# Serial chain with its fillers dealt out anew; points of tile 1 made inside it, those of tile t+2 beside tile t

## Chip, cores and metric

One Trainium2 chip. The kernel runs on its eight NeuronCores, one image of the batch on each, and the cores exchange nothing. A core has five engines with queues of their own: TensorE (PE; its weight loads are shown apart, as PEld), VectorE (DVE), ScalarE (ACT), GpSimd (POOL) and SyncE (SP, which issues most DMAs here). They wait for each other by semaphores. The metric is the device time of the slowest core, in microseconds (us), as the median of several runs.

## What is computed

`x` has 8 images of 128 channels and 128 x 128 pixels. Two layers follow each other: linear attention over the pixels, and a 3 x 3 convolution, each on a group-normalised input and with a residual.

```python
def _gn(v, G=32, eps=1e-5):            # per image and group of 4 channels
    ...
def _L0_conv_ref(x, w_qkv, w_out, b_out):
    qkv = jnp.einsum('bchw,oc->bohw', x, w_qkv)
    q, k, v = (qkv[:, 0], qkv[:, 1], qkv[:, 2])        # 4 heads of 32
    k = jax.nn.softmax(k, axis=-1)                     # over the pixels
    context = jnp.einsum('bhdn,bhen->bhde', k, v)
    out = jnp.einsum('bhde,bhdn->bhen', context, q)
    return jnp.einsum('bchw,oc->bohw', out, w_out) + b_out[None, :, None, None]
...
x = x + _L0_conv_ref(_gn(x), L0_conv_w_qkv, L0_conv_w_out, L0_conv_b_out)
x = x + _L1_conv_ref(_gn(x), L1_conv_weight)           # 3 x 3, padding 1
return x
```

## The kernel before

Since layer 0 is linear in its query, its output is a 128 x 128 matrix A times x plus an offset, once the attention's context is known. The kernel never forms layer 0's output: it folds A and the second normalisation into the convolution's weights and convolves x itself. The stages on each core:

1. **Head** (to about 38 us): x is loaded in 16 blocks; PE turns blocks and sums the second moments of x into `cov_ps`, for the second normalisation.
2. **Keys** (41 to 115 us): per block, PE makes the keys, DVE and ACT the exponentials, PE turns them and adds up the context (`gram`). DVE and POOL make the *points* beside it. A 3 x 3 convolution is done here by a transform along the rows: of every four output rows, six linear combinations of input rows ("points", one per *unit*) are formed, each is convolved along the width by three columns of taps, and the six products are put together again.
3. **The serial chain** (115 to 123.5 us): `chain(0)` to `chain(5)` on PE and `fold(0)` to `fold(6)` on DVE alternate on small matrices: context, value and output weights, head mask, query weights, then A (`a_full` and `a_rows`) and the statistics of the new x. Each `chain(n)` waits for `chain_in`, each `fold(n)` for `chain_out`. After `fold(6)` POOL raises the variance to the power -0.5 (`rstd1`, L1076), ACT scales A by it (`a_dev`, L717) and PE multiplies it into the taps: `compose(u)` (L511 to L514), one per unit. ACT takes each composed weight out as `wc_hi` (L722), DVE the rest as `wc_lo` (L926). While a link waits, PE runs *fillers*: products that belong elsewhere, or identity products without use (`keep_clock`, L370). Useful ones are the moments of two tail blocks (`split_tail`, L440, 8 products each, the last of which completes `cov_ps`), and the part of the middle taps that A alone determines (`compose_centre`, L470).
4. **The convolution** (125 us to the end): 8 tiles of 16 rows, the last in two halves (`PIECES`), six units each. A `unit(k)` is nine products of 128 x 512 into one bank of PSUM: for three columns high weight x high points, high x low, low x high. High and low are two parts of a number, each short enough for the fast product. `high(t, pair)` on ACT (L634) makes the high points of two units of tile t into `win_hi[t % 2]`, `low(t, pair)` on DVE (L840) the low ones into `win_lo`. `unit` waits for `win_lo_ready`, and in tile 0 for `weights_low` of its own unit. ACT and DVE put the products together (`take_far`, `far_sums`, `take_near`, `near_sums`, `spread_sums`, `last_products`), SP stores them.

Compose 0, 1 and 2 stand ahead of unit 0, compose 3, 4 and 5 ahead of units 1, 2 and 3. Behind unit 1 come the *tap columns* (`tap_columns`, L524, L526): products of one column that give the image's edges their share of the offset; DVE makes `edges` of them, for which `take_near` waits. An fp32 product shows as two instructions in the trace, one of the convolution as one.

All orders are written out by hand. The points of tiles 0, 5, 6 and 7 come from POOL (`take_points`), for which ACT scales at three places per tile (`SCALED_BESIDE` lists those places, three to a piece); tile 5 on POOL begins behind `rstd1`. `win_hi` and `win_lo` of tile 1 lie where the tail blocks' parts lie, so that they wait for `cov_done`.

## Time and profile before

| | us |
|---|---|
| time, median of 3 runs | 239.03 (238.99 to 239.14) |
| the profiled execution's own time | 239.18 |
| its slowest core (core 3), first to last instruction | 237.4 |
| spans of the eight cores | 234.3 to 237.4 |
| busy on core 3: PE, DVE, ACT, POOL | 227.6, 186.9, 114.5, 86.4 |

The profile is of one execution. Its page shows core 3, the slowest; the trace has the other cores too. "Busy" on PE means that a product was under way, not that PE ran at its peak, so that the tables are read with the granted clock: TensorE runs at 1.0 (2.4 GHz) or 0.5 (1.2 GHz). A row of the timeline gives start and duration in us from the span's start, the line of the code, and in brackets the engine's idle time before it and who ended it.

### The profile page before, as it was taken

How to read it: one execution, taken by the hardware profiler on the slowest of the kernel's cores; microseconds unless marked ns; L12 is line 12 of the kernel's file. 1: busy time of each engine (PE TensorE's matmuls, PEld its weight loads, DVE VectorE, ACT ScalarE, POOL GpSimd, SP SyncE). 2: the span in 40 equal slices, each digit the busy share in tenths (PEclk: the TensorE clock that was granted, in tenths of full speed). 3: DMA queues.
4: the chain of work that ended last, by engine and by line, in shares of the span. 5: the costliest groups of instructions: out<-in, count | busy, mean ns of one | idle time of the engine just before them, and what ended most of it. 6: DMA issues, size and time to landing. Idle time of an engine off the chain costs nothing.

```text
span 237.4 us, 3575 instructions; the slowest of 8 cores (234.3 to 237.4 us)
## 1 busy us (share of the span) xinstructions
PE 227.6 (96%) x1346; PEld 189.1 (80%) x1346; DVE 186.9 (79%) x264; ACT 114.5 (48%) x195; POOL 86.4 (36%) x56
## 2 busy tenths in 40 slices
PE   5789999899999999999999999999999999999994
PEld 5679999468778778779998877877878777777993
DVE  0689991789989989885533069999999999999754
ACT  2465761366766448748013073926373454433221
POOL 1198664000000000000039300596999999800000
PEclk9799999999999999999999799999999999999998
DMA  5999995013253253340000000403104040404242
GB/s 150 255 321 322 306 315 194 0 50 132 90 154 115 91 163 104 103 164 3 1 0 3 0 0 0 181 0 133 44 0 179 1 177 0 171 8 178 105 163 88
DMA packets 8321, 26.51 MB, mean 112 GB/s; under 512 B 1008, under 2 KB 3056, under 8 KB 7408
## 3 DMA queue, kind: packets, MB, share of 16 engines
q1 hardware_dynamic: 8160, 26.22, 32.9%
q8 instruction: 11, 0.18, 0.3%
q10 hardware_dynamic: 144, 0.07, 0.1%
q14 instruction: 6, 0.05, 0.1%
HBM read 17.89 MB, written 8.39 MB: 111 GB/s over the span
## 4 chain that ended last, share of the span: by engine, by line
PE 87%; DMA 5%; issue 2%; DVE 2%; SPq 1%; ACT 1%; POOL 0%; DVEq 0%; POOLq 0%; ACTq 0%
PE psum L549 15%; PE psum L550 15%; PE psum L551 15%; PE psum L424 12%; PE psum L397 11%; PE psum L409 6%; DMA x_all<-in_x 5%; PE psum L361 4%; PE psum L352 3%; PE psum L364 2%; DVE x_stats L750 1%; SPq L308 1%; PE psum L511 1%; PE psum L440 1%; PE psum L524 1%
## 5 line engine op out<-in xcount | busy, mean ns | idle before, releaser
L549 PE MATMUL psum<-win_hi,wc_hi 128*128 128x512 f32 (+1 forms) x162 | 61.7, 381 | 0.0
L550 PE MATMUL psum<-win_lo,wc_hi 128*128 128x512 f32 (+1 forms) x162 | 61.0, 376 | 0.0
L551 PE MATMUL psum<-win_hi,wc_lo 128*128 128x512 f32 (+1 forms) x162 | 60.8, 376 | 0.0
L840 DVE TENSOR_TENSOR win_lo<-points,win_hi 128x1024 fp32r<-128x1024 f32 x24 | 37.0, 1543 | 0.1
L549 PEld LDWEIGHTS psum<-win_hi,wc_hi 128*128 128x128 f32 x162 | 30.8, 190 | 6.7 <-DVE win_lo L840 0.3
L551 PEld LDWEIGHTS psum<-win_hi,wc_lo 128*128 128x128 f32 x162 | 30.9, 191 | 6.1
L550 PEld LDWEIGHTS psum<-win_lo,wc_hi 128*128 128x128 f32 x162 | 30.8, 190 | 6.1
L424 PE MATMUL psum<-space 128*128 128x129 f32 x256 | 31.2, 274 | 0.0
L397 PE MATMUL psum<-x_all,wk_now 128*128 128x512 f32 x64 | 29.9, 593 | 0.0
L424 PEld LDWEIGHTS psum<-space 128*128 128x128 f32 x256 | 29.8, 191 | 0.0
L1073 POOL MEMSET win_hi<- 128x48 f32 x2 | 0.3, 164 | 77.9 <-PE psum L440 55.9
L621 ACT ACTIVATE space<-psum 128x512 f32<-128x512 f32 x32 | 17.4, 594 | 22.6 <-PE psum L409 22.6
L779 DVE TENSOR_SCALAR_CACHE_REDUCE space<-psum,neg_max 128x1024 f32<-128x1024 f32 x16 | 20.5, 1283 | 9.5 <-PE psum L397 9.5
L750 DVE BATCH_NORM_STATS2 x_stats<-x_all 128x6 f32<-128x512 f32 x32 | 20.1, 681 | 9.8 <-DMA x_all<-in_x 9.7
L634 ACT ACTIVATE win_hi<-points 128x1024 fp32r<-128x1024 f32 x24 | 25.4, 1064 | 3.2 <-POOL points L1061 3.2
L409 PEld LDWEIGHTS psum<-ident,space 128*128 128x128 f32 x128 | 14.7, 141 | 9.7 <-issue 6.9
L611 ACT ACTIVATE space<-psum,neg_max 128x1024 f32<-128x1024 f32 x16 | 17.9, 1118 | 5.2 <-DVE space L779 5.2
L352 PE MATMUL psum<-ident,x_all 128*128 128x128 f32 x104 | 15.1, 292 | 4.1 <-DMA ident<-in_identity 2.5
L694 ACT ACTIVATE far_sb<-psum 128x512 f32<-128x512 f32 (+1 forms) x9 | 4.9, 548 | 28.7 <-PE psum L551 28.7
L409 PE MATMUL psum<-ident,space 128*128 128x128 f32 x128 | 16.8, 274 | 0.9 <-ACT space L611 0.8
L397 PEld LDWEIGHTS psum<-x_all,wk_now 128*128 128x128 f32 x64 | 11.0, 190 | 8.1 <-issue 8.1
L352 PEld LDWEIGHTS psum<-ident,x_all 128*128 128x128 f32 x104 | 12.5, 150 | 5.5 <-DMA ident<-in_identity 2.7
(155 smaller groups left out, 358.1 us busy)
## 6 DMA issues: line engine op xcount, KB each, us to landing
space<-in_x_turned SPq DMA_DIRECT2D x16, 516.0 KB, 3.3
x_all<-in_x SPq DMA_DIRECT2D x15, 512.0 KB, 14.1
out<-stage SPq DMA_DIRECT2D x7, 1024.0 KB, 4.0
x_all<-in_x SPq DMA_DIRECT2D x2, 256.0 KB, 20.1
out<-stage SPq DMA_DIRECT2D x1, 512.0 KB, 2.6
out<-stage SPq DMA_DIRECT2D x1, 256.0 KB, 2.2
out<-stage SPq DMA_DIRECT2D x2, 128.0 KB, 2.1
base<-in_w_top SPq DMA_DIRECT2D x1, 192.0 KB, 11.0
```

Source lines behind the costliest of these rows:

```text
L352: last = pe.transpose(head_bank(b)[:, i, :], block_of(b)[:, i * 128:(i + 1) * 128], ident[:, :])
L397: last = pe.matmul(place, wk_now[:, :], block_of(b)[:, half], start=True, stop=True)
L409: last = pe.transpose(et_banks[h][:, i * 128:(i + 1) * 128], e_block[:, b % 2, at:at + 128], ident[:, :])
L424: last = pe.matmul(gram_ps, et[:, b % 2, n, :], xt[:, b % TURNED, n, :], start=(n == 0), stop=(n == 2 * SUB - 1))
L549: pe.matmul(place, w_hi, hi, start=(c == 0), stop=False)
L550: pe.matmul(place, w_hi, lo, start=False, stop=False)
L551: last = pe.matmul(place, w_lo, hi, start=False, stop=(c == KSIZE - 1))
L611: act.activation(e_block[:, b % 2, :], key_ps[b % 2], ACT.Exp, bias=neg_max[:, b + 1:b + 2], scale=-1.0).then_inc(exp_ready, 1)
L634: act.activation(inner(pair_of(win_hi[t % 2], pair)), pair_of(points_of(t), pair), ACT.Identity).then_inc(win_hi_ready, 1)
L750: last = dve.bn_stats(x_stats[:, 6 * j:6 * j + 6], block_of(b)[:, h * HALF:(h + 1) * HALF])
L779: dve.tensor_scalar(e_block[:, b % 2, :], key_ps[b % 2], 1.0, neg_max[:, b:b + 1], ALU.mult, ALU.min, accum_out=neg_max[:, b + 1:b + 2]).t ...
L840: dve.tensor_tensor(lo, pair_of(points_of(t), pair), hi.bitcast(f32), ALU.subtract).then_inc(win_lo_ready, 1)
```

## The change

On PE, in the chain: the 16 products of the tail blocks, 8 behind `chain(0)` and 8 behind `chain(1)`, are dealt out as 5, 4 and 7 behind `chain(0)`, `chain(1)` and `chain(2)`. The identity products behind `chain(2)` go, those ahead of the composes are four instead of six, and of the four `compose_centre` two move behind `chain(5)`. On DVE: `second`, for which `cov_done` must be there, is made behind `fold(3)`'s copy instead of ahead of it; the sum of `form` is taken by the multiplying instruction itself instead of a reduction of its own, and `offset_eps` moves behind it.

Behind the chain: ACT makes tile 1's `high(1, 0)` and `high(1, 1)` ahead of `a_dev`, and DVE `low(1, 0)` straight behind `fold(6)`. In the convolution, `high` and `low` of tile t+2 take the places of those of tile t+1, later within the tile, since they wait for the units that still read that window. `unit` does its six products with high weights first and waits for its low weights only then. Banks of the units are shifted by one, so that a unit doesn't write into the bank of its own composed weight. Compose 2 moves behind unit 0, each further one a unit later. The tap columns are made in three pieces, behind units 0, 1 and 2. The places at which ACT scales for POOL's tiles come earlier.

```diff
+TAIL_LINKS = ((0, 5), (5, 9), (9, 16))
+TAPS_AFTER = {0: (0, 3), 1: (3, 6), 2: (6, 9)}
-WARM_LINKS = (2, 3, 4)
+WARM_LINKS = (3, 4)
-SCALED_BESIDE = ((-1, 3, 4), (6, 8, 9), (11, 14, 15))
+SCALED_BESIDE = ((-1, 0, 1), (3, 4, 6), (8, 9, 11))
-WARM_FIRST, WARM_KEYS, WARM_LINK, WARM_CHAIN = 8, 3, 3, 6
+WARM_FIRST, WARM_KEYS, WARM_LINK, WARM_CHAIN = 8, 3, 3, 4
...
-            return psum[:, (FIRST_BANK + k) % BANKS, :]
+            return psum[:, (FIRST_BANK - 1 + k) % BANKS, :]
...
                 if t == 0:
-                    pe.wait_ge(weights_low, i + 1)
+                    pe.wait_ge(weights_high, i + 1)
...
-                    pe.matmul(place, w_hi, hi, start=(c == 0), stop=False)
-                    pe.matmul(place, w_hi, lo, start=False, stop=False)
-                    last = pe.matmul(place, w_lo, hi, start=False, stop=(c == KSIZE - 1))
+                    pe.matmul(place, wc_hi[:, i, w], hi, start=(c == 0), stop=False)
+                    pe.matmul(place, wc_hi[:, i, w], lo, start=False, stop=False)
+                if t == 0:
+                    pe.wait_ge(weights_low, i + 1)
+                for c in range(KSIZE):
...
+                    last = pe.matmul(place, wc_lo[:, i, w], win_hi[t % 2][:, i, quads, dx:dx + WIDTH], start=False, stop=(c == KSIZE - 1))
...
+            high(1, 0)
+            high(1, 1)
             act.wait_ge(rows_taken, 1)
             act.wait_ge(rstd1_ready, 1)
             act.activation(a_dev[:, :], a_rows[:, :], ACT.Identity, scale=rstd1[:, 0:1]).then_inc(a_dev_ready, 1)
...
-                    then(form_ready, 1, dve.scalar_tensor_tensor(out=form[:, :], in0=form_ps, scalar=1.0 / PIXELS,
-                                                                 in1=a_rows[:, :], op0=ALU.mult, op1=ALU.mult))
-                    then(form_summed, 1, dve.reduce_sum(form_sum[:, :], form[:, :], axis=mybir.AxisListType.X))
+                    dve.scalar_tensor_tensor(out=form[:, :], in0=form_ps, scalar=1.0 / PIXELS, in1=a_rows[:, :],
+                                             op0=ALU.mult, op1=ALU.mult, accum_out=form_sum[:, :]).then_inc(form_summed, 1)
...
-            for u in range(UNITS):
-                weight_low(u)
-            edge_tables()
+            low(1, 0)
+            weight_low(0)
+            weight_low(1)
+            low(1, 1)
+            low(1, 2)
+            weight_low(2)
...
-                ahead = t + 1 < TILES
-                if ahead:
-                    low(t + 1, 0)
+                ahead = t + 2 < TILES
                 far_sums(p)
                 if ahead:
-                    low(t + 1, 1)
+                    low(t + 2, 0)
+                if p == 0:
+                    weight_low(3)
+                    edge_tables()
+                    weight_low(4)
                 near_sums(p)
+                if p == 0:
+                    weight_low(5)
```

What this does to the order of the instructions is shown at three places. First PE, from the fillers behind `chain(0)` to `chain(3)`; `tail_parts` are the tail blocks' products, `ident` the identity products. Before:

```order
L440 MATMUL psum<-tail_parts_57 128x256 [waits tail_low]
L440 MATMUL psum<-tail_parts_57 128x256 x7
L479 MATMUL psum<-dve_sums,wv_sb 128x128 [waits chain_weights_loaded,chain_in]
L440 MATMUL psum<-tail_parts_57 128x256 [waits tail_low]
L440 MATMUL psum<-tail_parts_57 128x256 x7
L481 MATMUL psum<-wo_sb,dve_sums 128x128 [waits chain_in]
L370 MATMUL psum<-ident 128x128 x3
L484 MATMUL psum<-dve_sums,wq_now 128x128 [waits chain_in]
```

Now:

```order
L445 MATMUL psum<-tail_parts_57 128x256 [waits tail_low]
L445 MATMUL psum<-tail_parts_57 128x256 x4
L484 MATMUL psum<-dve_sums,wv_sb 128x128 [waits chain_weights_loaded,chain_in]
L445 MATMUL psum<-tail_parts_57 128x256 x3
L445 MATMUL psum<-tail_parts_57 128x256 [waits tail_low]
L486 MATMUL psum<-wo_sb,dve_sums 128x128 [waits chain_in]
L445 MATMUL psum<-tail_parts_57 128x256 x7
L489 MATMUL psum<-dve_sums,wq_now 128x128 [waits chain_in]
```

The eight and eight are five, four and seven, and the identity products between `chain(2)` and `chain(3)` are gone. The second of the two blocks starts in the middle of the pieces and has its wait there.

Second DVE, from `fold(6)` on. Before:

```order
L916 COPY x1_group<-psum 128x1 [waits chain_out]
L917 SCALAR_TENSOR_TENSOR var1_eps<-x1_group,psum 128x1 [waits group_taken]
L919 TENSOR_TENSOR x1_bias<-x1_offset,x1_group 128x1
L926 TENSOR_TENSOR wc_lo_59<-psum,wc_hi_58 128x384 [waits weights_high] x6
L932 TENSOR_TENSOR tap_sums<-psum,tap_factor 128x9 [waits constants_set,taps_done]
L933 TENSOR_TENSOR edges<-tap_sums 128x3 [waits tap_sums_ready]
L934 TENSOR_TENSOR edges<-tap_sums 128x3
```

Now:

```order
L940 COPY x1_group<-psum 128x1 [waits chain_out]
L941 SCALAR_TENSOR_TENSOR var1_eps<-x1_group,psum 128x1 [waits group_taken]
L943 TENSOR_TENSOR x1_bias<-x1_offset,x1_group 128x1
L866 TENSOR_TENSOR win_lo1_56<-points,win_hi1_54 128x8x128 [waits win_hi_ready]
L950 TENSOR_TENSOR wc_lo_59<-psum,wc_hi_58 128x384 [waits weights_high] x2
L866 TENSOR_TENSOR win_lo1_56<-points,win_hi1_54 128x8x128 [waits win_hi_ready] x2
L950 TENSOR_TENSOR wc_lo_59<-psum,wc_hi_58 128x384 [waits weights_high]
L978 TENSOR_TENSOR far_sum_63<-far_sb_60,psum 128x4x128 [waits far_taken,unit_done]
L979 SCALAR_TENSOR_TENSOR far_sum_63<-psum,far2_sb_61 128x4x128
L866 TENSOR_TENSOR win_lo0_55<-points,win_hi0_53 128x8x128 [waits win_hi_ready]
L950 TENSOR_TENSOR wc_lo_59<-psum,wc_hi_58 128x384 [waits weights_high]
```

The low weights (`wc_lo`) no longer follow each other: tile 1's low points (`win_lo1`) stand ahead of and between them, and the first of tile 2 (`win_lo0`) ahead of the low weight of unit 3.

Third PE around the tap columns (`offset_dev` with `base`). Before, behind unit 1:

```order
L549 MATMUL psum<-win_hi0_53,wc_hi_58 128x512
L550 MATMUL psum<-win_lo0_55,wc_hi_58 128x512
L551 MATMUL psum<-win_hi0_53,wc_lo_59 128x512
L524 MATMUL psum<-offset_dev,base 128x1 [waits offset_dev_ready]
L524 MATMUL psum<-offset_dev,base 128x1 x2
L526 MATMUL psum<-x1_bias,tap_ident 128x1
L524 MATMUL psum<-offset_dev,base 128x1 x6
L514 MATMUL psum<-base,dve_sums 128x384
```

Now, behind unit 0, from its low products on:

```order
L561 MATMUL psum<-win_hi0_53,wc_lo_59 128x512 [waits weights_low]
L561 MATMUL psum<-win_hi0_53,wc_lo_59 128x512 x2
L530 MATMUL psum<-offset_dev,base 128x1 [waits offset_dev_ready]
L530 MATMUL psum<-offset_dev,base 128x1 x2
L532 MATMUL psum<-x1_bias,tap_ident 128x1
L516 MATMUL psum<-base,dve_sums 128x256
L517 MATMUL psum<-base,dve_sums 128x128
```

One piece of nine columns has become three of three, each with a compose behind it and a unit between it and the next.

## Rows read from the trace of the kernel before

**Rows 1.** Cores: span from first to last instruction, mean granted clock of TensorE

```profile
core 4: 237.1 us, clock 0.990
...
core 7: 235.5 us, clock 0.998
```

**Rows 2.** Timeline, core 4, PE: start, duration (us), engine, line, operation, tiles, [idle before]

```profile
123.20 0.48 PE L511 MATMUL psum<-base,dve_sums 128*128 128x256 f32 x1 [0.18 <-ACT dve_sums L717]
```

**Rows 3.** Timeline, core 7, PE, the same instruction

```profile
123.17 0.48 PE L511 MATMUL psum<-base,dve_sums 128*128 128x256 f32 x1 [0.18 <-ACT dve_sums L717]
```

**Rows 4.** Windows, core 3: stretch, length, busy PE PEld DVE ACT POOL, clock, DMA

```profile
134.00:136.00 2.00, 2.00 (x7) 1.53 (x6) 0.56 (x1) 0.29 (x1) 0.00 (x0) 0.50 0.00 0
...
145.00:155.00 10.00, 10.00 (x44) 8.01 (x43) 9.88 (x12) 7.93 (x15) 4.05 (x3) 1.00 0.27 107
```

**Rows 5.** Timeline, core 3, PE: the tap columns and the compose behind them

```profile
130.72 0.72 PE L524 MATMUL psum<-offset_dev,base 128*128 128x1 f32 x6
...
132.87 0.89 PE L514 MATMUL psum<-base,dve_sums 128*128 128x384 f32 x2
```

**Rows 6.** Timeline, core 3, PE's weight loads along the chain

```profile
116.06 0.31 PEld L479 LDWEIGHTS psum<-dve_sums,wv_sb 128*128 128x128 f32 x2
...
116.28 1.01 PEld L440 LDWEIGHTS psum<-tail_parts 128*128 128x128 f32 x8
...
117.23 0.31 PEld L481 LDWEIGHTS psum<-wo_sb,dve_sums 128*128 128x128 f32 x2
...
118.41 0.30 PEld L484 LDWEIGHTS psum<-dve_sums,wq_now 128*128 128x128 f32 x2 [0.20 <-DVE dve_sums L894]
...
120.64 0.97 PEld L470 LDWEIGHTS psum<-tap_ident,dve_sums 128*128 128x128 f32 x8
...
121.53 0.30 PEld L491 LDWEIGHTS psum<-x_moments,gmat 128*128 128x128 f32 x2
...
121.75 1.42 PEld L370 LDWEIGHTS psum<-ident 128*128 128x128 f32 x12
...
123.55 0.30 PEld L511 LDWEIGHTS psum<-base,dve_sums 128*128 128x128 f32 x2 [0.37 <-ACT dve_sums L717]
...
124.20 0.30 PEld L511 LDWEIGHTS psum<-base,dve_sums 128*128 128x128 f32 x2
```

**Rows 7.** Timeline, core 3, DVE, POOL and ACT along the chain

```profile
115.41 0.41 DVE L889 TENSOR_SCALAR dve_sums<-psum,means,rstd 128x128 f32<-128x128 f32 x1 [0.58 <-PE psum L476]
...
116.59 0.29 DVE L892 TENSOR_TENSOR dve_sums<-psum,mask 128x128 f32<-128x128 f32 x1 [0.77 <-PE psum L479]
...
120.78 0.29 DVE L911 TENSOR_REDUCE form_sum<-dve_sums 128x1 f32<-128x128 f32 x1
...
121.10 0.16 DVE L913 TENSOR_TENSOR x_moments<-offset_eps,form_sum 128x1 f32<-128x1 f32 x1
...
122.28 0.15 DVE L919 TENSOR_TENSOR x_bias<-x_offset,x_group 128x1 f32<-128x1 f32 x1
...
122.45 0.56 POOL L1076 TENSOR_TENSOR rstd<-var_eps,minus_half 128x1 f32<-128x1 f32 x1 [4.56 <-DVE var_eps L917]
...
123.09 0.40 ACT L717 ACTIVATE dve_sums<-dve_sums,rstd 128x128 f32<-128x128 f32 x1 [3.66 <-POOL rstd L1076]
...
124.50 0.49 ACT L722 ACTIVATE wc_hi<-psum 128x384 fp32r<-128x384 f32 x1 [0.82 <-PE psum L512]
```

**Rows 8.** Timeline, core 3, DVE and POOL in the convolution

```profile
149.28 1.22 DVE L840 TENSOR_TENSOR win_lo<-points,win_hi 128x1024 fp32r<-128x1024 f32 x1
...
150.87 1.30 POOL L1052 TENSOR_TENSOR points<-points,pool_sums 128x512 f32<-128x512 f32 x1 [18.14 <-ACT pool_sums L586]
...
151.78 1.47 DVE L840 TENSOR_TENSOR win_lo<-points,win_hi 128x1024 fp32r<-128x1024 f32 x1
...
152.24 2.16 POOL L1055 TENSOR_TENSOR points<-points,pool_sums 128x512 f32<-128x512 f32 x1
...
158.90 3.42 DVE L840 TENSOR_TENSOR win_lo<-points,win_hi 128x1024 fp32r<-128x1024 f32 x1
```

More of the change, by code:

```diff
@@ L433, in whole_tail, with split_tail @@
                     pe.matmul(cov_ps[:, 0:CH], pixels, pixels, start=False, stop=False)
-            def split_tail(n):
-                pe.wait_ge(tail_low, n + 1)
-                for i in range(2 * SUB):
+            def split_tail(link):
+                for at in range(*TAIL_LINKS[link]):
+                    n, i = divmod(at, 2 * SUB)
+                    if i == 0:
+                        pe.wait_ge(tail_low, n + 1)
                     parts = tail_parts[:, n, i, :]
-                    last = pe.matmul(cov_ps, parts[:, 0:CH], parts, start=False, stop=(n + 1 == len(SPLIT_TAIL) and i + 1 == 2 * SUB))
-                if n + 1 == len(SPLIT_TAIL):
+                    last = pe.matmul(cov_ps, parts[:, 0:CH], parts, start=False, stop=(at + 1 == TAIL_LINKS[-1][1]))
+                if link + 1 == len(TAIL_LINKS):
                     last.then_inc(cov_done, 1)
@@ L495, in _ @@
                 chain(n)
[L496 removed]
+                if n < len(TAIL_LINKS):
                     split_tail(n)
@@ L504, in _ @@
                     pe.wait_ge(weights_made, WEIGHT_PARTS)
-                    for u in range(WITH_CENTRE):
+                    for u in range(2):
                         compose_centre(u)
@@ L515, in compose, with tap_columns @@
                 last.then_inc(composed, 1)
-            def tap_columns():
+            def tap_columns(begin, end):
                 pe.wait_ge(offset_dev_ready, 1)
-                for g, u in enumerate((2, 4, 5)):
-                    for c in range(KSIZE):
-                        with_x1 = u < WITH_CENTRE and c == KSIZE - 1
-                        place = taps_ps[:, KSIZE * g + c:KSIZE * g + c + 1]
-                        last = pe.matmul(place, base[:, u, c * CH:(c + 1) * CH], offset_dev[:, :], start=True, stop=not with_x1)
-                        if with_x1:
-                            last = pe.matmul(place, tap_ident[:, u, :], x1_bias[:, :], start=False, stop=True)
-                last.then_inc(taps_done, 1)
+                for at in range(begin, end):
+                    g, c = divmod(at, KSIZE)
+                    u = (2, 4, 5)[g]
+                    with_x1 = u < WITH_CENTRE and c == KSIZE - 1
+                    place = taps_ps[:, at:at + 1]
+                    last = pe.matmul(place, base[:, u, c * CH:(c + 1) * CH], offset_dev[:, :], start=True, stop=not with_x1)
+                    if with_x1:
+                        last = pe.matmul(place, tap_ident[:, u, :], x1_bias[:, :], start=False, stop=True)
+                if end == KSIZE * KSIZE:
+                    last.then_inc(taps_done, 1)
             def unit(k):
@@ L558, in _ @@
             for k in range(len(PIECES) * UNITS):
-                if 2 + k < UNITS:
-                    compose(2 + k)
+                if k and 1 + k < UNITS:
+                    compose(1 + k)
                 unit(k)
-                if k == 1:
-                    tap_columns()
+                if k in TAPS_AFTER:
+                    tap_columns(*TAPS_AFTER[k])
         @block.scalar
@@ L737, in _ @@
                 beside_pair(PAIRS * p + 2)
+                if ahead:
+                    high(t + 2, 2)
         @block.vector
```

49 lines of the change are left out of this document (30 added, 19 removed).

## Prediction

> **What bounds the kernel now.** I began with the times of the cores, since the slowest core is the metric, and then went stage by stage. Two cores leave the chain together: the first compose (L511) starts at 123.20 us on core 4 [rows 2] and at 123.17 us on core 7 [rows 3]. Yet core 4 ends at 237.1 and core 7 at 235.5 [rows 1]. The difference, 1.6 us, lies between: on core 3, as on 1 and 4, the granted clock is 0.50, its 1.2 GHz level, at 134 to 136 us [rows 4]; on core 7 it stays at its 2.4 GHz level. What PE did just before are the tap columns: 20 one-column products from 130.72 to 132.87 us [rows 5], 2.15 us with next to nothing streamed. So the slowest core (3, span 237.4) pays 1.6 us for this. After that the convolution is PE's: at 145 to 155 us PE is busy for 10.00 of 10 us; DVE with 9.88 is close behind [rows 4], but PE has no idle time to put down to it. Before it lies the serial chain, from 115 to 123.5 us, where PE, DVE, POOL and ACT hand one small matrix to each other. What is gained there moves everything behind it.
>
> **The chain's links.** A link is counted from weight load to weight load on PE [rows 6], with DVE's product ahead of it [rows 7].
> - Link 1: DVE is done at 115.41 + 0.41 = 115.82, but the load comes at 116.06, behind eight tail loads of 1.01/8 = 0.126 us each. With five in front PE is free at about 115.7, and the load follows DVE by 0.06 (as L511 follows ACT, 123.09 + 0.40 to 123.55): 115.88, a gain of 0.18.
> - Link 2: DVE ends at 116.59 + 0.29 = 116.88, the load is at 117.23, again behind eight tail loads. Four now: DVE's end is earlier by 0.18, so the load is at 116.76, in all 0.47 earlier.
> - Link 3: seven tail loads stand here instead of six identity loads. The pair of loads of a link takes 0.22 (116.06 to 116.28): 116.76 + 0.22 + 7 x 0.126 = 117.86 for a load at 118.41 before, 0.55 earlier. It is the fillers that end last, so the two operations that make `second` gain nothing by going behind DVE's copy; they must only be out of the way of the next copy, which may cost 0.1.
> - Link 5: before, the load at 121.53 stood behind eight centre loads (120.64 + 0.97 = 121.61), although DVE was done at 121.10 + 0.16 = 121.26. Four centre loads end at 121.13, so DVE decides. There the reduction (L911, 0.29) goes, and an accumulator read and `offset_eps` come in its place: a gain between 0 and 0.29, I take 0.13. Load at 121.26 - 0.13 + 0.06 = 121.19: 0.34 earlier.
>
> Together 0.55 - 0.05 + 0.34, about **0.85 us** (bounds 0.5 and 1.0). ACT's two high points of tile 1 go into its wait of 3.66 us before L717 [rows 7], where two operations of about 1 us each fit: hidden.
>
> **The step behind the chain.** POOL's power (L1076) starts at 122.45, when DVE's variance is there; DVE's last small operation of the chain (L919) ends at 122.43 [rows 7]. Before, DVE then had nothing until the weights came. Now `low(1, 0)` stands there, its input long made, so that DVE starts it at the same moment as POOL its power, some hundredths earlier. Do these two get in each other's way? The rows on L840 show that they do [rows 8]: alone it takes 1.22 us and POOL's L1052 1.30; POOL's L1055, alike, begun while L840 ran (151.78 + 1.47 = 153.25), took 2.16 and ended at 154.40, 1.15 after L840. POOL got nothing until DVE was through. No row shows this for a POOL operation on one column, so the bounds are 0 and the whole of L840. I take the whole, as the rows agree at every place where both run. `low(1, 0)` then lasts from 121.5 to 122.72 (with the 0.85), POOL ends 0.56 - 0.15 behind that at 123.13 where it ended at 123.01 before. **The 0.85 us are gone, 0.12 is lost.** The Trainium skill ("SBUF — State Buffer", section "Who interferes with whom") puts it as a rule: a VectorE instruction with two SBUF inputs and a GpSimd instruction that reads SBUF exclude each other, and whoever issues first keeps the port for the whole instruction. By that rule the one-column power waits too; the trace agrees for the wide ones (2.16 beside 1.30).
>
> **What PE does meanwhile.** Twelve identity and centre loads follow link 5, as before: 121.75 + 1.42, that is to 122.32 with the 0.85, and the first compose comes at 123.67 instead of 123.55. PE stands idle for 1.35 us, where it was 0.38. Just ahead of it are short products only. That is a stretch of the kind that cost cores 1, 3 and 4 their clock: shorter than the 2.15 us of the taps, but with thinner work around it. If the clock falls here, the composes and unit 0 run at 1.2 GHz: two composes of 0.65 take that much longer each, a part of unit 0 too: between 1.1 and 1.7 us by where it falls; I take 1.5, near the 1.6 of the taps.
>
> **Start of the convolution.** The taps now go in pieces of 8, 6 and 6 products (0.86, 0.64, 0.64 us), each between units of nine full products. There the clock has no reason to fall: minus 1.6 us on the cores that had it. Three pieces instead of one: 0 to 0.2 us for the seams, I take 0.1. Unit 0 can start when the first high weights are out, 124.50 + 0.49 [rows 7], 1.5 us behind the first compose, not 2.15 as before, since it need not wait for low weights; but compose 2, taken from in front of it, comes behind it with the same 0.65 (123.55 to 124.20 [rows 6]). So that is nothing gained and nothing lost. The low weights of unit k must be out when its six high products are through; DVE now puts `low(1, 1)`, `low(1, 2)` and `low(2, 0)` between them, which the last rival below is about.
>
> **The convolution.** High and low points of tile t+2 beside tile t stand a whole tile ahead of their use (54 products, some 12 us at 44 in 10 us [rows 4]), so lateness of a microsecond or three on ACT or DVE reaches nobody. POOL's tiles come earlier: its wait of 18.14 us for ACT at tile 5 [rows 8] goes. Then POOL runs beside DVE in tile 0 and is through sooner at the end. PE was at 10.00 of 10 and stays there: 0.
>
> **The sum**, on the profiled execution (239.18 us, span 237.4, 1.78 around it; the median of the runs is 239.03, 0.15 below): core 3 without the fallen clock 237.4 - 1.6 = 235.8; plus 0.12 (power held) and 0.1 (seams) = 236.0; plus 1.5 for the clock falling in the new gap on at least one of the late cores = 237.5. With 1.78 - 0.15 this gives **239.1 us**: one fall of the clock is traded for another. Its own range is 238.6 to 239.6.
>
> **Rivals.**
> 1. POOL's power comes first to the port, or one column needs no port. For it: the starts are within 0.1 us. Then the chain keeps its 0.85 and the gap stays at 0.4 us, without a fall: 235.8 - 0.85 + 0.1 = 235.05, that is 236.7 (236.4 to 237.0).
> 2. The power is held, but the clock stays up on all late cores. For it: the gap is shorter than the taps were, and five of eight cores kept their clock even there. Against it: one late core is enough, and there are four (1, 3, 4, 7). 236.0 gives 237.6.
> 3. On the slower side: to case 1's fall comes a wait of PE in unit 3. Its low weights stand on DVE behind `low(1, 1)`, `low(1, 2)` and `low(2, 0)`. Alone these are 3 x 1.22; beside POOL, which now works through tile 5 just then, the longest shows 3.42 [rows 8]. With some 3 us of other work (an estimate) DVE needs 7 to 13 us for it, and it can start about 2.7 us behind the first compose. PE gets there 1.5 + three units of 9 x 10/44 = 2.05 + taps 2.15 + three composes of 0.65 + 1.35 for six products = 13.1 us behind the first compose. It decides where two of the three meet POOL's longest operations; with all three PE waits 2.7 + 13.3 - 13.1 = 2.9 us, I take 1.2: 240.3. Against it: half of POOL's operations are short and cost DVE less.
> 4. That the links do not shorten at all (0.5 is the lower bound) changes rival 1 by 0.35 and stays inside its range.
>
> **How the numbers follow.** Forecast 0.45, rival 1 0.27, rival 2 0.15, rival 3 0.13. A measurement of this kernel can tell about 0.2% (0.5 us) from no change. Rivals 1 and 2 are faster by more; the forecast's own range lies mostly inside, and some of it on either side; rival 3 is slower. Faster 0.44, same 0.38, slower 0.18. The range from 236.5 to 239.6 takes in the forecast and both faster rivals and leaves out rival 3.
>
> **What would show it.** In the changed profile: the load of link 5 at about 120.7 on core 3 (if the head starts as late) shows the links right. POOL's power at about 1.5 us rather than 0.56, with `low(1, 0)` running beside it, shows the port; at 0.56 rival 1 holds. The clock at 0.5 between 123 and 127 us on a late core, and at 1.0 from 130 to 140, shows the trade; at 1.0 in both, rival 2. A wait of a low-weight load on DVE in unit 3 is rival 3. I am wrong altogether if PE waits in tile 2 or later, or if the taps cost the clock again in pieces.

## The result and the profile after

The kernel became **slower**: 240.46 us (median of 20 runs) beside 238.99 us for the kernel before on the same chip, a ratio of 1.0052 (95% interval 1.0039 to 1.0065), or some 1.2 us. The forecast was 239.1 with a range up to 239.6. The profiled execution took 240.25 us; its slowest core is 0.

Cores of the changed kernel (span, mean granted clock), beside [rows 1]:

```profile
core 0: 238.5 us, clock 0.993
core 1: 237.3 us, clock 0.996
core 2: 235.3 us, clock 1.000
...
core 7: 236.8 us, clock 0.986
```

Core 7 leaves the chain as late as core 0 and yet ends 1.7 us sooner. We come back to that at the end of this section.

**The chain.** Weight loads of PE (start, duration), first in the kernel before on core 3, where chain(0) starts (it has no row in [rows 6]), then in the changed kernel on core 0, from chain(0) to the load of link 5:

```profile
114.99 0.14 PEld L476 LDWEIGHTS psum<-ident,gram 128*128 128x128 f32 x1
```

```profile
114.72 0.14 PEld L481 LDWEIGHTS psum<-ident,gram 128*128 128x128 f32 x1
...
115.60 0.30 PEld L484 LDWEIGHTS psum<-dve_sums,wv_sb 128*128 128x128 f32 x2
...
116.47 0.30 PEld L486 LDWEIGHTS psum<-wo_sb,dve_sums 128*128 128x128 f32 x2
...
117.53 0.31 PEld L489 LDWEIGHTS psum<-dve_sums,wq_now 128*128 128x128 f32 x2
...
120.27 0.30 PEld L496 LDWEIGHTS psum<-x_moments,gmat 128*128 128x128 f32 x2
```

From chain(0) on, the four loads come after 0.88, 1.75, 2.81 and 5.55 us. Before they came after 1.07, 2.24, 3.42 and 6.54 [rows 6]. The chain is 0.99 us shorter.

**The step behind it.** DVE, POOL, ACT and PE of the same core (timeline; beside the POOL, ACT and PE rows of [rows 7] and [rows 2]):

```profile
121.10 1.22 DVE L866 TENSOR_TENSOR win_lo<-points,win_hi 128x1024 fp32r<-128x1024 f32 x1
...
121.19 1.54 POOL L1109 TENSOR_TENSOR rstd<-var_eps,minus_half 128x1 f32<-128x1 f32 x1 [3.00 <-DVE var_eps L941]
...
122.82 0.40 ACT L731 ACTIVATE dve_sums<-dve_sums,rstd 128x128 f32<-128x128 f32 x1 [2.37 <-POOL rstd L1109]
...
123.28 0.70 PE L516 MATMUL psum<-base,dve_sums 128*128 128x256 f32 x2 [1.17 <-ACT dve_sums L731]
```

POOL's power on one column takes 1.54 us where it took 0.56: it ends at 122.73, 0.41 us behind `low(1, 0)` (121.10 + 1.22 = 122.32). That gives the whole 0.99 us back.

**The clock.** Windows of core 0 (stretch, length, busy PE PEld DVE ACT POOL, granted clock, DMA, GB/s), beside [rows 4]:

```profile
122.00:126.00 4.00, 2.81 (x14) 2.27 (x14) 1.46 (x4) 2.19 (x5) 4.00 (x3) 1.00 0.02 4
...
130.00:134.00 4.00, 4.00 (x23) 3.40 (x22) 4.00 (x5) 1.88 (x3) 3.92 (x2) 1.00 0.00 0
...
144.00:154.00 10.00, 10.00 (x44) 7.99 (x43) 8.13 (x8) 5.34 (x11) 3.19 (x2) 1.00 0.26 107
```

It is 1.00 both behind the gap of 1.17 us and where the taps now stand in pieces, on all eight cores.

**Unit 5.** DVE, POOL, ACT and PE of core 0 at 136 to 142 us:

```profile
136.66 1.30 POOL L1088 TENSOR_TENSOR points<-points,pool_sums 128x512 f32<-128x512 f32 x1
137.91 1.28 POOL L1091 TENSOR_TENSOR points<-pool_sums,points 128x512 f32<-128x512 f32 x1
...
136.71 1.27 DVE L959 TENSOR_TENSOR edges<-edges,tap_sums 128x3 f32<-128x3 f32 x1
138.01 1.21 DVE L960 TENSOR_SCALAR edges<-edges,x_group 128x3 f32<-128x3 f32 x1
...
139.31 0.68 ACT L696 ACTIVATE near_sb<-psum,edges 128x504 f32<-128x504 f32 x1 [3.13 <-DVE edges L960]
...
140.71 0.50 ACT L737 ACTIVATE wc_hi<-psum 128x384 fp32r<-128x384 f32 x1
...
141.35 0.48 PE L555 MATMUL psum<-win_hi,wc_hi 128*128 128x512 f32 x1 [0.64 <-ACT wc_hi L737]
```

Each of the two edge operations ends with one of POOL's operations. ACT waits 3.13 us for the edges, and the weights of unit 5 stand behind that wait on ACT. PE, which had no wait in the first tile before, waits for them.

**The end.** SP's issues of the last three stores (durations min/median/max, first and last start) and their time to landing, core 0, then core 2:

```profile
L342 SPq DMA_DIRECT2D out<-stage x3: 378/383/2098, 233.2 to 234.1; - x3
...
DMA to landing us min/median/max: 2.4/3.8/3.9
```

```profile
L342 SPq DMA_DIRECT2D out<-stage x3: 378/383/497, 231.8 to 232.7; - x3
...
DMA to landing us min/median/max: 2.1/2.1/2.2
```

And the DMA queues of core 0 at 234 to 235 us (packets, MB, share): q1 are the stores, q8 carries instructions. Below them is q8 on core 2 at 228 to 229 us.

```profile
q1 hardware_dynamic: 344, 0.29, 89.7%
q8 instruction: 1, 0.02, 9.9%
```

```profile
q8 instruction: 1, 0.02, 5.8%
```

On cores 0, 1, 3 and 6 a packet of instructions (16 KB, the last of eleven on its queue) goes among the final stores; on cores 2, 4, 5 and 7 it went at 228 to 230 us, ahead of them. The trace doesn't say whose instructions they are; they are taken for PE's, since in the runs below a change in PE's instructions alone moves the packet. Where it is late, the third issue takes 1.9 to 2.1 us in place of 0.5 (cores 0, 3 and 6), or a store lands after 4.1 us in place of 2.2 (core 1). Which cores end late seems to change with the execution: in three of the 20 no core's span is above 237.2 us, and these took 238.64, 238.74 and 239.02 us.

Four legs of a core's time can be taken from the starts of matmuls: chain(0) to the first compose, that to the first matmul of tile 1, that to the end of the last matmul, that to the last instruction.

| kernel, core | chain(0) to compose | to tile 1 | to last matmul | to the end |
|---|---|---|---|---|
| before, 3 (clock fell) | 8.45 | 20.70 | 89.64 | 3.46 |
| before, 7 | 8.45 | 19.19 | 89.59 | 3.48 |
| after, 7 | 8.43 | 20.27 | 89.63 | 3.47 |
| after, 0 | 8.45 | 20.27 | 89.63 | 5.24 |

Against the core whose clock fell, the changed kernel wins 0.43 us ahead of tile 1 and loses 1.78 at the end. What stays the same is that chain(0) starts at 113.4 to 115.1 us, by core, in both profiles. The questions for the experiments: is the late packet the cause of the late end, and what brings it there? And are the other three terms (power, edges, taps) what the rows suggest?

### The profile page after: what moved, and what is told of

It is laid out like the page before. It is cut to its first block, busy times and chain, and to the rows that moved or that the text cites. A ratio compares the mean times of both kernels' runs of the same rounds, so it can differ in the third digit from the quotient of the medians.

```text
span 238.5 us, 3555 instructions; the slowest of 8 cores (235.3 to 238.5 us)
## 1 busy us (share of the span) xinstructions
PE 226.7 (95%) x1336; PEld 188.7 (79%) x1336; DVE 192.7 (81%) x264; ACT 115.5 (48%) x195; POOL 86.4 (36%) x56
## 4 chain that ended last, share of the span: by engine, by line
PE 80%; DVE 6%; DMA 5%; issue 4%; ACT 1%; SPq 1%; POOL 1%; DVEq 0%; POOLq 0%; ACTq 0%
PE psum L555 13%; PE psum L561 13%; PE psum L556 13%; PE psum L427 12%; PE psum L400 11%; PE psum L412 6%; DMA x_all<-in_x 5%; PE psum L364 4%; PE psum L355 3%; PE psum L367 2%; DVE win_lo L866 2%; SPq L311 1%; PE psum L445 1%; PE psum L436 1%; DVE wc_lo L950 1%
## 5 line engine op out<-in xcount | busy, mean ns | idle before, releaser
L555 PE MATMUL psum<-win_hi,wc_hi 128*128 128x512 f32 (+1 forms) x162 | 60.4, 379 | 0.7 <-ACT wc_hi L737 0.6
L556 PE MATMUL psum<-win_lo,wc_hi 128*128 128x512 f32 (+1 forms) x162 | 59.3, 372 | 0.0
L561 PE MATMUL psum<-win_hi,wc_lo 128*128 128x512 f32 (+1 forms) x162 | 43.0, 373 | 0.0
L866 DVE TENSOR_TENSOR win_lo<-points,win_hi 128x1024 fp32r<-128x1024 f32 x24 | 38.0, 1585 | 1.0 <-ACT win_hi L646 0.9
L561 PEld LDWEIGHTS psum<-win_hi,wc_lo 128*128 128x128 f32 x162 | 28.9, 189 | 6.2 <-DVE wc_lo L950 0.3
L355 PE MATMUL psum<-ident,x_all 128*128 128x128 f32 x104 | 16.2, 311 | 2.7 <-DMA ident<-in_identity 2.2
L355 PEld LDWEIGHTS psum<-ident,x_all 128*128 128x128 f32 x104 | 14.0, 163 | 3.9 <-DMA ident<-in_identity 2.5
L1001 DVE SCALAR_TENSOR_TENSOR stage<-far_sum,stage 128x1024 f32<-128x1024 f32 (+1 forms) x9 | 16.5, 1837 | 0.1
```

Of the source, the lines that this page charges most:

```text
L355: last = pe.transpose(head_bank(b)[:, i, :], block_of(b)[:, i * 128:(i + 1) * 128], ident[:, :])
L555: pe.matmul(place, wc_hi[:, i, w], hi, start=(c == 0), stop=False)
L556: pe.matmul(place, wc_hi[:, i, w], lo, start=False, stop=False)
L561: last = pe.matmul(place, wc_lo[:, i, w], win_hi[t % 2][:, i, quads, dx:dx + WIDTH], start=False, stop=(c == KSIZE - 1))
L866: dve.tensor_tensor(lo, pair_of(points_of(t), pair), hi.bitcast(f32), ALU.subtract).then_inc(win_lo_ready, 1)
```

## The experiments

The table has the legs of each run, on the core that ended last or within 0.02 us of it, with the ratio to the kernel before on the same chip (the medians themselves are from several chips, so ratios are compared):

| run | legs, us | median us | ratio (95% interval) |
|---|---|---|---|
| twenty instructions back | 8.43, 20.25, 89.63, 3.47 | 239.12 | 0.998 (0.9968 to 0.9992) |
| eight back | 8.43, 20.28, 89.63, 3.49 | 238.60 | 0.9988 (0.9973 to 1.0004) |
| before, minus twenty | 8.44, 20.73, 89.63, 3.47 | 239.56 | 1.0003 (0.9986 to 1.0019) |
| power first | 7.45, 21.20, 89.60, 5.47 | 241.06 | 1.0063 (1.0048 to 1.0078) |
| weights 5 first | 8.43, 19.38, 89.63, 5.62 | 240.06 | 1.0037 (1.0019 to 1.0055) |
| weights 5 first, eight back | 8.43, 19.37, 89.60, 3.46 | 238.03 | 0.9941 (0.9929 to 0.9953) |
| no warming behind the chain | 8.43, 20.65, 89.60, 3.47 | 239.85 | 1.0014 (1.0004 to 1.0023) |
| before, taps in pieces | 8.44, 19.12, 89.64, 3.48 | 237.69 | 0.9955 (0.9938 to 0.9972) |
| three repairs, a | 7.46, 19.66, 90.07, 3.47 | 237.46 | 0.9941 (0.9925 to 0.9957) |
| three repairs, b | 7.46, 19.23, 93.93, 3.52 | 241.09 | 1.010 (1.0079 to 1.0121) |
| chain and taps alone | 7.46, 19.12, 89.64, 3.44 | 237.15 | 0.9914 (0.9891 to 0.9937) |

### The end: twenty instructions back, eight back, and before with twenty fewer

The changed kernel has five warming products fewer, each of two weight loads and two matmuls: 1336 of either kind where there were 1346, so 20 instructions of PE less. Put back where PE waits anyway:

```diff
-WARM_FIRST, WARM_KEYS, WARM_LINK, WARM_CHAIN = 8, 3, 3, 4
+WARM_FIRST, WARM_KEYS, WARM_LINK, WARM_CHAIN = 12, 3, 3, 5
```

> The changed kernel with five more warming products, 20 TensorE instructions, put where TensorE waits anyway: four at the very start, ahead of the wait for the identity, and one in the gap before compose(0). No other engine's work is touched. Theory F: on cores 0, 1, 3 and 6 the last instruction packet of the changed kernel landed among the final stores because TensorE's program had become 20 instructions shorter; with 2813 instructions again (as before) the last packet comes ahead of the stores, L342's three waits of SP total about 1.45 us on every core in place of 2.8 to 3.05, and the median falls by 1.5 to 2 us to 238.4 to 239.0, level with the kernel before. Rival R: the late stores have another cause (all cores storing at once, the order of the last stores); then it stays at 240.2 to 240.6 with L342 at 3 us on some cores.

On every core the last packet now goes at 226 to 229 us, and the last stores of the slowest core (5) are as before:

```profile
L342 SPq DMA_DIRECT2D out<-stage x3: 378/382/492, 234.1 to 235.1; - x3
...
DMA to landing us min/median/max: 2.1/2.1/2.2
```

The ratio falls from 1.0052 to 0.998, 1.7 us, as theory F said. The opposite edit, on the kernel before:

```diff
-WARM_LINKS = (2, 3, 4)
+WARM_LINKS = (3, 4)
-WARM_FIRST, WARM_KEYS, WARM_LINK, WARM_CHAIN = 8, 3, 3, 6
+WARM_FIRST, WARM_KEYS, WARM_LINK, WARM_CHAIN = 8, 3, 3, 4
```

> The kernel before with only the change's own removal of warming products: none behind chain(2), four instead of six behind the last link, 20 TensorE instructions fewer (2793). Theory F: the last instruction packet moves behind the final stores on some cores, as in the changed kernel; there the end takes 4.4 us from VectorE's last operation in place of 2.7, and the median goes from 239.0 up to 240 to 241. Rival R: the count does nothing, and it stays at 239.0. A third reading, that the removed warming products cost clock in the chain, would show as a granted clock below 1.00 at 117 to 125 us, with the time up by 0.5 us or more and the end at 2.7 us.

Nothing: 1.0003, the packet at 227 to 230 us, the end 3.5 to 3.7 us behind the last matmul on all cores. So the count of instructions by itself doesn't do it; F as it was put, "because of 20 instructions fewer", fell. What stands is the packet's place. With eight of the twenty:

```diff
-WARM_FIRST, WARM_KEYS, WARM_LINK, WARM_CHAIN = 8, 3, 3, 4
+WARM_FIRST, WARM_KEYS, WARM_LINK, WARM_CHAIN = 10, 3, 3, 4
```

> The changed kernel with two more warming products at the start, 8 TensorE instructions of the 20. The last instruction packet comes at instruction 2735 on four cores of the changed kernel and behind the last matmul on the other four; with 20 more at 2717 to 2724 on all. If the packet's place goes by the position of an instruction in the program, 8 more move it to 2727 or so and away from the end on every core: no late stores (L342 1.45 to 1.65 us in place of 3), time 1.4 to 1.8 us under that of the changed kernel, a ratio of 0.998. If it goes by a threshold between 8 and 20, some cores are still late and the ratio stays at 1.004 to 1.006.

No late core, 0.9988. Over all thirteen profiles (104 cores) the separation is clean. On 15 cores (four of the changed kernel, three of "power first", all eight of "weights 5 first") the packet starts 1.0 to 2.1 us behind the end of the last matmul, and the program ends 4.7 to 5.6 us behind it. On the other 89 the packet comes at least 1.8 us ahead of that point, and the end takes 3.4 to 3.7 us. No profile shows one without the other. Twice only warming instructions were put back into the changed kernel, and once into the kernel with weights 5 first (below); each time the packet moved and the late end was gone. Those edits touch no store and nothing near the end, so the late end hangs on where this packet goes. How a packet that takes 0.9 to 1.6 us makes the end 1.2 to 2.1 us later is not shown.

The Trainium skill ("Runtime: NRT & Kernel Launch", section "Instruction fetch mechanics") says that instructions are fetched in 16 KiB blocks by the engine's own DMA queue, at a cost that is mostly hidden. The trace agrees on the size (16 KB in one packet), and on the hiding for 89 cores.

On the 15 late cores 2792 of PE's 2793 instructions had begun when the packet went, all but the semaphore instruction that closes the program. On the other four cores of the changed kernel it was 2735 to 2737. Why cores with the same program differ in this isn't told by any run.

### The power first

```diff
+            dve.wait_ge(rstd1_ready, 1)
             low(1, 0)
             weight_low(0)
```

> The changed kernel with one wait more: VectorE begins low(1,0) only when GpSimd's power has ended. Theory P: the power takes 0.56 us, as before, in place of 1.54, so the scaled matrix a_dev and with it compose(0) come 0.9 to 1.0 us earlier, TensorE's gap before compose(0) falls from 1.17 to about 0.2 us, and the time falls by 0.8 to 1.0 us to about 239.5. Rival: low(1,0), begun 0.6 us later and beside GpSimd's next operations, then ends after wc_hi(0) and pushes weight_low(0) and the rest of VectorE's row behind; unit 3's or 4's low weights come late by up to 0.5 us, and 0.4 us or less is left of the gain. It doesn't touch the end, so the late stores stay (L342 at 3 us on some cores).

POOL, DVE, and PE on core 5:

```profile
121.84 0.56 POOL L1110 TENSOR_TENSOR rstd<-var_eps,minus_half 128x1 f32<-128x1 f32 x1 [2.99 <-DVE var_eps L941]
...
122.43 3.37 DVE L866 TENSOR_TENSOR win_lo<-points,win_hi 128x1024 fp32r<-128x1024 f32 x1 [0.60 <-POOL rstd L1110]
...
122.95 0.70 PE L516 MATMUL psum<-base,dve_sums 128*128 128x256 f32 x2 [0.19 <-ACT dve_sums L731]
...
140.33 0.97 PE L561 MATMUL psum<-win_hi,wc_lo 128*128 128x512 f32 x3 [0.40 <-DVE wc_lo L950]
141.95 0.47 PE L555 MATMUL psum<-win_hi,wc_hi 128*128 128x512 f32 x1 [0.65 <-ACT wc_hi L737]
```

The mechanism is right to the hundredth: 0.56 us again, and the first leg 7.45 us in place of 8.45. But the expected 0.8 to 1.0 us did not come: the second leg grows from 20.27 to 21.20. `low(1, 0)`, now beside POOL's next operations, takes 3.37 us and holds up the low weights of unit 0 (unit 0 to unit 1 in 4.07 us in place of 3.65), unit 4 waits 0.40, unit 5 waits as before. The rival described it. The late packet is there on three cores as well, so the ratio stays above 1. A gain ahead of a wait that hangs on POOL's and DVE's rows is no gain until that wait is gone.

### Weights 5 first, alone and with eight instructions back

```diff
                     weight_high(4)
+                    weight_high(5)
                 take_near(p)
...
-                if p == 0:
-                    weight_high(5)
...
                     weight_low(4)
+                    weight_low(5)
                 near_sums(p)
-                if p == 0:
-                    weight_low(5)
```

> The changed kernel with the weights of unit 5 made ahead of what waits for the edge tables: weight_high(5) ahead of take_near(0) on ScalarE, weight_low(5) ahead of near_sums(0) on VectorE. Theory E: TensorE's waits before unit 5 (0.64 us for wc_hi(5), and the rest of that stretch, 1.36 us busy of 2.00) are due to the edge tables' 3.4 us, with ScalarE's row queued behind them; the waits go, and the time falls by 0.6 to 1.0 us to about 239.6. Rival: take_near(0) and near_sums(0) are no earlier, and unit 7, whose bank unit 1 must leave, or tile 1's windows come late instead, so that 0.3 us or less is won. It doesn't touch the end (L342 stays at 3 us on some cores).

PE's wait at unit 5 is gone and the second leg is 19.38, 0.89 us less, in the middle of what theory E said. The ratio fell by only 0.0015 (1.0037 for the changed kernel's 1.0052, with intervals that overlap), and now all eight cores had the late packet. One of the last stores of core 3 takes 4.3 us to land:

```profile
DMA to landing us min/median/max: 2.3/2.4/4.3
```

With the eight instructions of above as well:

> The changed kernel with the weights of unit 5 first (as in the run of that alone) and the eight TensorE instructions back at the start. In the run of the weights alone all eight cores got the last instruction packet behind the last matmul and seven of eight ended 4.9 us or more behind it, so that 0.85 us won at unit 5 showed as 0.35 us at most. Theory F and E together: the last packet comes before 231 us on every core, the end takes 3.5 us from the last matmul in place of 4.7 to 5.6, first compose to tile 1 takes 19.4 us, and the ratio is 0.995 to 0.9965. If the late stores belong to this order of ScalarE's and VectorE's work and not to the packet, the ratio stays at 1.002 to 1.004. Set against the run with three repairs (0.9941) it also gives the power's part in that: 0.3 to 0.5 us, a ratio of 0.9955 to 0.9965.

0.9941, a little better than expected: no late packet on any core, both gains are there. PE in core 3 at 140 to 142 us, where it was busy for 1.37 us of 2.00 in the changed kernel:

```profile
140.00:142.00 2.00, 2.00 (x10) 1.59 (x9) 1.73 (x4) 2.00 (x5) 0.74 (x1) 1.00 0.00 0
```

### The clock: taps in pieces, and no warming behind the chain

The kernel before with this part alone (`tap_columns` as in the changed kernel):

```diff
-                if k == 1:
-                    tap_columns()
+                if k in TAPS_AFTER:
+                    tap_columns(*TAPS_AFTER[k])
```

> The kernel before with one part of the change alone: the nine tap columns in three pieces of three, behind units 0, 1 and 2, in place of one piece behind unit 1. Theory C: on some cores the granted clock of the kernel before falls to 0.50 for about 3.4 us behind the one piece (cores 1, 3, 4 of its first profile; 0 to 3 and 7 in the run with 20 instructions fewer) and costs these cores 1.5 to 1.6 us; in pieces no core's clock falls at 130 to 140 us, the step from unit 2 to unit 3 takes 2.7 us on every core in place of 4.3 on those, and the median falls by 1.0 to 1.6 us (ratio 0.993 to 0.996). Rival: the fall moves to another stretch or the edge tables, which get their last column about 2.4 us later, hold up take_near(0) and the units behind it; then the ratio is 0.998 to 1.003.

0.9955; the median is 1.3 us lower. The granted clock on the slowest core (5) is 1.00 where core 3 of the kernel before had 0.50 [rows 4], and it is so on all cores:

```profile
134.00:138.00 4.00, 4.00 (x21) 3.17 (x21) 1.06 (x6) 1.48 (x3) 0.00 (x0) 1.00 0.00 0
```

The second leg is 19.12 us, 1.58 less than on a core whose clock fell, and no longer than on one where it didn't. (The step from unit 2 to unit 3 was expected at 2.7 us; it is 3.4, since the last piece of the taps now lies in it. Units 0 to 3 together count.) So the pieces cost nothing, and the fall was worth the 1.6 us that the prediction gave it, on a core that has it.

The step of the prediction that had the clock fall in the new gap was tried with a longer one:

```diff
-WARM_FIRST, WARM_KEYS, WARM_LINK, WARM_CHAIN = 8, 3, 3, 4
+WARM_FIRST, WARM_KEYS, WARM_LINK, WARM_CHAIN = 12, 5, 3, 0
```

> The changed kernel with no warming product at all behind chain(5) (four before), and four more at the start and two more ahead of the keys, where TensorE waits: as many TensorE instructions behind it to the end, and so the same place of the last packet, as in the run with eight back. TensorE's gap ahead of compose(0) grows from 1.17 to about 2.2 us. The step of the prediction that failed said that the clock falls to half behind a gap of 1.35 us, for 3.4 us, at a price of 1.5 us. If the gap's length were only a little short, the granted clock is now 0.50 somewhere in 123 to 130 us, unit 0 to unit 1 takes 4.5 to 5.2 us in place of 3.65, and the ratio is 1.004 to 1.006. Rival: the clock doesn't fall for a gap of this size at this place at all; the time is that of the run with eight back, a ratio of 0.998 to 1.000.

PE's gap ahead of the compose is 2.06 us on all cores. The clock falls on cores 1, 2, 3, 6 and 7; on 0, 4 and 5 it doesn't. PE's gap and windows of core 3:

```profile
123.09 0.70 PE L516 MATMUL psum<-base,dve_sums 128*128 128x256 f32 x2 [2.06 <-ACT dve_sums L731]
```

```profile
124.00:128.00 4.00, 4.00 (x14) 3.23 (x12) 3.09 (x3) 1.93 (x3) 3.92 (x3) 0.57 0.01 4
128.00:130.00 2.00, 2.00 (x15) 1.87 (x14) 2.00 (x2) 1.11 (x3) 2.00 (x2) 1.00 0.00 0
```

So the danger was real, and the four products that the change left stood between it and the clock. The price was not: unit 0 to unit 1 takes 5.02 us in place of 3.65, but the second leg grows by only 0.3 to 0.4 us, and the ratio by 0.26% against "eight back" (their intervals just meet). The slow stretch is absorbed by the wait at unit 5: on core 3 unit 5 starts without one. So the expectation was right on the fall and wrong on the price: the ratio is 1.0014, between the expected 1.004 and the rival's 1.000.

### All together

Version a has the three repairs (twenty instructions, weights 5 first, power first), with this order on DVE:

```diff
-                if ahead:
-                    low(t + 2, 0)
                 if p == 0:
                     weight_low(3)
+                if ahead:
+                    low(t + 2, 0)
+                if p == 0:
+                    weight_low(4)
                     edge_tables()
-                    weight_low(4)
+                    weight_low(5)
                 near_sums(p)
-                if p == 0:
-                    weight_low(5)
```

> The changed kernel with three repairs together: the 20 TensorE instructions of the first experiment, weights 5 ahead of take_near(0) and near_sums(0), and low(1,0) behind GpSimd's power, with weight_low(3) and weight_low(4) ahead of the edge tables. From the kernel with 20 instructions put back (ratio 0.998): 0.75 us less for the wait at unit 5, 0.5 us less for the power (0.95 less TensorE's 0.4 us wait for wc_lo(0)), so 1.2 us less, a ratio of 0.992 to 0.994. First compose to tile 1 in 19.8 us in place of 20.3. Rival G, that the gains hide each other: the power's gain is given back at a later wait of units 3 to 5, as in the run of the power alone; then only 0.5 to 0.8 us is won, a ratio of 0.995 to 0.996. Should the last instruction packet land among the final stores on some cores again, 1.7 us are lost and the ratio is about 1.000.

0.9941, at the edge of what was expected. It is also the ratio of "weights 5 first, eight back", so that the ratios show nothing of the 0.3 to 0.5 us expected of the power. The first leg keeps its 7.46, but 0.28 us of that goes at unit 0 as above and 0.44 in the third leg, where PE now waits for DVE once (0.23 us at 193 us; no wait shows the rest). Version b puts `low(1, 0)` and its kin behind the weights instead:

```diff
-            low(1, 0)
             weight_low(0)
             weight_low(1)
+            low(1, 0)
             low(1, 1)
-            low(1, 2)
             weight_low(2)
...
-                if ahead:
-                    low(t + 2, 0)
                 if p == 0:
+                    low(1, 2)
                     weight_low(3)
...
                 near_sums(p)
                 if ahead:
+                    low(t + 2, 0)
                     low(t + 2, 1)
```

> As the run with three repairs, but low(1,0) stands behind weight_low(1), where it can't meet the power and can't hold up wc_lo(0), and VectorE's three lows of tile 1 and low(2,0) go behind the weights that TensorE wants next. The whole 0.95 us of the power is won and 0.75 us at unit 5: 1.7 us less than the kernel with 20 instructions put back, a ratio of 0.990 to 0.992; first compose to tile 1 in 19.4 us. Rival: low(2,0) and low(1,2), begun 7 us later, push the edge tables or VectorE's sums of tile 0 behind, and TensorE waits for a free bank at units 8 to 12 by 0.5 us or more: a ratio of 0.993 or above. A late last packet would add 1.7 us.

The start is as expected (19.23), but the ratio is 1.010. From 180 to 186 us DVE and POOL are both busy for 5.9 of 6.0 us, and PE waits 2.5 to 2.6 us for DVE at 182 us on all cores; there the clock falls too, on three of them. That DVE falls behind because two lows now follow each other in each tile is likely, but no run tests it. Core 6:

```profile
182.62 0.73 PE L555 MATMUL psum<-win_hi,wc_hi 128*128 128x512 f32 x1 [2.58 <-DVE stage L1011]
```

The last run leaves out what had to be repaired: the kernel before with the taps in pieces and the new chain, and tile 1's points, weights and edges where they were.

```diff
+TAIL_LINKS = ((0, 5), (5, 9), (9, 16))
+TAPS_AFTER = {0: (0, 3), 1: (3, 6), 2: (6, 9)}
-WARM_LINKS = (2, 3, 4)
+WARM_LINKS = (3, 4)
-WARM_FIRST, WARM_KEYS, WARM_LINK, WARM_CHAIN = 8, 3, 3, 6
+WARM_FIRST, WARM_KEYS, WARM_LINK, WARM_CHAIN = 8, 3, 3, 4
...
```

(`split_tail`, `fold`, `tap_columns` and the two loops of `compose_centre` are those of the changed kernel.)

> The kernel before with two parts of the change and without the others: the taps in three pieces, and the chain's fillers and VectorE's row in the chain dealt out anew (covariance products behind three links, the second moments behind chain_in(4), the sum in one operation). Tile 1's high and low points stay behind the chain, the weights and edge tables stay where the kernel before has them. Theory P+E: what ate the chain's 0.99 us in the changed kernel was low(1,0) beside the power and the edge tables beside GpSimd; with neither, the power takes 0.56 us, compose(0) comes 0.85 to 1.0 us earlier after chain(0) than in the kernel before (7.6 to 7.7 us in place of 8.56), the clock stays, and the ratio is 0.991 to 0.993, 0.85 to 1.0 us under the run with the taps in pieces alone (0.9955). Rival: the shorter chain meets a later end of something else (TensorE's last fillers, ScalarE's a_dev), so that 0.3 us or less is won: 0.994 to 0.996. With 2793 TensorE instructions in the order of the kernel before, the last packet is expected ahead of the stores, as in the run with 20 fewer.

0.9914 (0.9891 to 0.9937), **the fastest of all**, 2.1 us under the kernel before and faster than the changed one. POOL, PE and DVE on core 6, one of the two slowest:

```profile
121.80 0.55 POOL L1082 TENSOR_TENSOR rstd<-var_eps,minus_half 128x1 f32<-128x1 f32 x1 [3.00 <-DVE var_eps L923]
...
122.91 0.70 PE L515 MATMUL psum<-base,dve_sums 128*128 128x256 f32 x2 [0.18 <-ACT dve_sums L725]
...
137.34 0.17 DVE L941 TENSOR_TENSOR edges<-edges,tap_sums 128x3 f32<-128x3 f32 x1
137.54 0.23 DVE L942 TENSOR_SCALAR edges<-edges,x_group 128x3 f32<-128x3 f32 x1
```

With nothing of DVE beside it the power takes 0.55 us; with POOL idle the edge operations take 0.17 and 0.23 us in place of 1.27 and 1.21. So what this run leaves out of the change cost more than it gave: tile 1's points in the chain, those of tile t+2 beside tile t, the new order of composes and weights, POOL's earlier places and the shifted banks. Against "weights 5 first, eight back", where unit 5 and the end are repaired, this run still has 0.97 us less in the first leg, which is the power, and 0.25 less in the second. No run splits the rest by part.

## Why the prediction was wrong

- **Links: right.** 0.85 us forecast, 0.99 measured, just inside the upper bound. By load the gains are 0.19, 0.49, 0.61 and 0.99; forecast were 0.18, 0.47, 0.55 and 0.84. DVE ends last on links 1 and 2 now, as forecast (on link 1 at 115.14 + 0.41 = 115.55, with the load at 115.60), and the seven tail loads on link 3.
- **Power held, gain gone: right**, 1.54 us against 1.53 in the forecast's working (121.60 to 123.13); the first leg is 8.45 us before and after. Rival 1 is out. That the two get in each other's way is shown from both sides by "power first" and by "chain and taps alone".
- **PE's gap: 1.17 us, forecast 1.35. The clock falling in it, 1.5 us: this step failed.** It rested on likeness to the taps. The clock stayed at 1.00 on all cores, so the term was 0. A gap of 2.06 us did make it fall, on five of eight, and then the rest of the row hid most of the price.
- **Taps in pieces: right**, 1.6 us forecast, 1.58 in the second leg of the run of that alone.
- **Start of the convolution, 0.1 us for the seams: this step failed.** The second leg is 1.08 us longer than on a core whose clock stayed. It is rival 3's kind, DVE beside POOL, but not its place: unit 3's low weights were out at 135.88 us, 1.04 ahead of their products. The edge operations on three columns stood at nothing in the sum; beside POOL three of the four (L957, L959, L960) take 0.6 to 1.3 us each in place of 0.16 to 0.23, and in ACT's row the weights of unit 5 had been put behind them. "Weights 5 first" takes 0.89 us of it away; the other 0.19 was not traced.
- **Convolution 0: right** (89.63 for 89.59).
- **The end was taken as unchanged: this step failed too**, by 1.6 to 2.0 us on four cores. No part of the change touches a store. The instruction packets are in the page's list of queues, but their place in time was not looked at.

On the forecast's own numbers: 239.1 less 1.5 (clock) is 237.6, rival 2's time; with 1.0 (the start of the convolution, 0.9 of it unit 5) and 1.8 (the end) it is 240.4, for the measured 240.46. These sizes come from the profiles, so this only shows that no large term is left over. The range missed because two terms, both on the slower side, had no case at all. Rival 3's 240.3 lies near the measured time by luck: neither the fall of the clock nor the wait at unit 3, of which it was made, was there.

## What to carry to other kernels

When work of two engines that hinder each other is moved side by side, cost the small operations too, and then read what stands behind them in the row of every engine that waits for them. After a change in the number or order of TensorE's instructions, look at when its last instruction packet goes: among the final stores it cost 1.7 us here, and eight idle instructions at the start of the program moved it. And test the parts of a change alone: two parts of this one win 0.9%, the whole loses 0.5%.

## What was not expected of the hardware

- One packet of 16 KB of instructions among the last stores goes with either a slow issue on SP (1.6 to 2.1 us for 0.5) or a late landing (3.6 to 4.3 us for 2.2), on 15 of 15 cores. What decides when it goes, among cores of one program, is open.
- A VectorE operation on 128x3 elements, 0.17 us alone, takes 1.27 us beside GpSimd (L959). The Trainium skill ("SBUF — State Buffer", section "Who interferes with whom") says that a VectorE instruction with two SBUF inputs contends with a GpSimd instruction that reads SBUF. The trace agrees, for inputs as small as these. L960, whose second input is only a column of scalars, takes 1.21 us in place of 0.23 at the same place; what makes it wait isn't told by any run.
- The clock: behind 1.17 us without a matmul at this place it stayed at 1.00 on eight of eight cores, behind 2.06 us it fell to 0.50 on five of eight, and behind the 2.5 to 2.6 us at 182 us in version b on three of eight.
